# Inverted softmax sums of the large cross-attentions: FP32 spread against a three-part BF16 spread with a split on GpSimd

**Profiler page.** How to read it: one execution, slowest core, us unless ns; L and a number is a source line. 1 busy time by engine, 2 the same in 40 slices (tenths; PEclk the granted TensorE clock), 3 DMA queues, 4 the chain that set the end, 5 groups by cost and what they waited for, 6 DMA issues and landing times. The chain is left out here.

```text
span 4857.9 us, 72084 instructions
## 1 busy us (share of the span) xinstructions
PE 3994.1 (82%) x24476; PEld 2122.8 (44%) x24476; DVE 2709.5 (56%) x6288; ACT 1798.6 (37%) x2747; POOL 991.8 (20%) x971
## 2 busy tenths in 40 slices
PE   5767799999986659999977787787668699999994
PEld 2334344444445533444434555544334344444442
DVE  5655666656645546666635544334546555555546
ACT  2254244444432114555533320123445244444433
POOL 5846222221200021111103200000026201001001
PEclk9889799999997758999988887687789699999996
DMA  1000110111000020000000000121000000000000
GB/s 41 0 6 1 34 36 26 29 31 31 26 29 5 8 24 11 11 11 11 8 21 1 3 0 2 22 55 30 16 9 1 34 21 20 20 29 20 20 17 7
DMA packets 121006, 88.27 MB, mean 18 GB/s; under 512 B 104734, under 2 KB 110174, under 8 KB 119774
## 3 DMA queue, kind: packets, MB, share of 16 engines
q1 hardware_dynamic: 120798, 85.55, 6.6%
HBM read 64.14 MB, written 20.86 MB: 17 GB/s over the span
## 5 line engine op out<-in xcount | busy, mean ns | idle before, releaser
L1956 DVE TENSOR_REDUCE L_cross_score_max_parts<-L_cross_scores 128x1 f32<-128x512 f32 (+1 forms) x1344 | 815.3, 652 | 562.1 <-PE L_cross_scores L2105 553.8
L2222 ACT ACTIVATE L_cross_expsT<-L_cross_scoresT 128x800 f32<-128x800 f32 x768 | 608.4, 835 | 741.8 <-PE L_cross_scoresT L2122 741.6
L2122 PE MATMUL L_cross_scoresT<-L_cross_q,L_cross_keys 64*128 64x400 f32 x3072 | 616.3, 510 | 32.5 <-DMA L_cross_q<-L_cross_max_by_tile 30.4
L2131 PE MATMUL L_cross_attended<-L_cross_expsT,L_cross_z 128*64 128x400 f32 x3072 | 600.1, 512 | 0.0
L2479 DVE TENSOR_REDUCE L_cross_score_max_parts<-L_cross_scores 128x1 f32<-128x512 f32 (+1 forms) x672 | 410.3, 652 | 208.8 <-PE L_cross_scores L2581 202.1
L2714 ACT ACTIVATE L_cross_expsT<-L_cross_scoresT 128x800 f32<-128x800 f32 x352 | 275.6, 834 | 281.3 <-PE L_cross_scoresT L2596 281.3
L2122 PEld LDWEIGHTS L_cross_scoresT<-L_cross_q,L_cross_keys 64*128 64x128 f32 x3072 | 284.8, 189 | 180.1 <-issue 65.0
L2105 PE MATMUL L_cross_scores<-L_cross_keys_half,L_cross_q_half 64*128 64x512 f16 (+1 forms) x1344 | 338.7, 378 | 28.4 <-DVE L_cross_score_max_parts L1956 18.7
L2131 PEld LDWEIGHTS L_cross_attended<-L_cross_expsT,L_cross_z 128*64 128x64 f32 x3072 | 186.5, 136 | 230.5 <-issue 185.7
L2105 PEld LDWEIGHTS L_cross_scores<-L_cross_keys_half,L_cross_q_half 64*128 64x128 f16 x1344 | 92.1, 93 | 433.2 <-DVE L_cross_score_max_parts L1956 298.0
L174 POOL TENSOR_TENSOR L_cross_x_norm_rstd<-L_cross_x_norm_var_eps,_cross_x_norm_minus_half 100x1 f32<-100x1 f32 x48 | 26.8, 558 | 946.0 <-DVE L_cross_x_norm_var_eps L147 946.0
(11 more groups left out here) (657 smaller groups left out, 6823.9 us busy)
## 6 DMA issues: line engine op xcount, KB each, us to landing
L_cross_keys_in_dram<-L_cross_keys SPq DMA_DIRECT2D x16, 768.0 KB, 3.5
L_cross_keys<-L_cross_keys_in_dram SPq DMA_DIRECT2D x16, 768.0 KB
L_cross_ctxT<-ctx_cols SPq DMA_DIRECT2D x32, 361.0 KB, 4.1
L_cross_ctx<-ctx_rows SPq DMA_DIRECT2D x32, 352.0 KB
L_cross_z_in_dram<-L_cross_z SPq DMA_DIRECT2D x16, 384.0 KB, 4.7
L_cross_z<-L_cross_z_in_dram SPq DMA_DIRECT2D x16, 384.0 KB
weights<-L_self_weights_in SPq DMA_DIRECT2D x2, 1218.0 KB, 6.7
weights<-L_experts_weights_in SPq DMA_DIRECT2D x1, 2306.5 KB, 9.2
```

The costliest lines, as they stand in the source:

```text
L1956: nc.vector.tensor_reduce(top3[:, at, k:k + 1], s_ps[s][:, 0:width], AX.X, ALU.max).then_inc(s_read.sem, 1)
L2122: last = nc.tensor.matmul(t_ps[n % 2][:, s, 0:GROUP], keys[i][on, c * 128:(c + 1) * 128], q[i][on, f * GROUP:(f + 1) * GROUP], start=True, ...
L2131: last = nc.tensor.matmul(o_ps[64 * s:64 * s + 64, 0:GROUP], z[i][:, c, 0, :], p[n % 4][:, s, :], start=(c == 0), stop=(c == STEPS_UNIT - 1))
L2222: nc.scalar.activation(p[n % 4][:, :, :], t_ps[n % 2][:, :, 0:GROUP], ACT.Exp, scale=scale).then_inc(exp_done.sem, 1)
```

**Timings so far.**

- median of three runs: 4859.39 us
- profiled execution, its time: 4859.67 us
- its span in the trace: 4857.9 us
- granted TensorE clock, mean over the span: 0.885
- TensorE matmul busy: 3994.1 us (82%)
- TensorE weight load busy: 2122.8 us (44%)
- VectorE busy: 2709.5 us (56%)
- ScalarE busy: 1798.6 us (37%)
- GpSimd busy: 991.8 us (20%)

**Task.**

```python
yn = ln(y, lny_g, lny_b)                  # context, 1444 x 64
q = einsum('btc,hcd->bhtd', xn, wq)
k = einsum('btc,hcd->bhtd', yn, wk)
v = einsum('btc,hcd->bhtd', yn, wv)
a = softmax(einsum('bhsd,bhtd->bhst', q, k) * D ** (-0.5), axis=-1)
o = einsum('bhst,bhtd->bhsd', a, v)
o = o.transpose(0, 2, 1, 3).reshape(x.shape[0], x.shape[1], H * D)
x_out = x + o @ li1_w + li1_b
```

**Change tried.** The spread matrix is stored three times, at rows 0, 32 and 64 of 72 rows, and copied once per stage into BF16. GpSimd splits the inverted sums into three BF16 parts (the rounded value, the rounded rest, the rounded rest of that) on those same rows, by six operations with a drain behind each, and the four spread products read BF16 operands of 72 rows where they read FP32 operands of 8 rows. TensorE waits for the split and no longer for the reciprocal. The bias is no longer a ninth product of the output projection: it is spread over 100 rows once per stage, and GpSimd adds it to Z after VectorE has written it. A semaphore of another stage is renamed to one that exists already.

```diff
@@ pack_cross_mha
+    thrice = np.zeros((72, 4 * 128), np.float32)
+    for part in range(3):
+        thrice[32 * part:32 * part + 8] = spread_of.reshape(8, 4 * 128)
...
@@ cross_mha_stage, GpSimd
             def prepare(b, i, after):
                 xnorm.power(pool, b)
+                if after:
+                    split_inverse(b - 2, 1)
                 if not reuse:
                     normalise_context(b, i, after)
...
+            def split_inverse(b, f, after=True):
+                unit = core.ones[0:UNIT_HEADS, 0:1].to_broadcast([UNIT_HEADS, T])
+                pool.wait_ge(inv_ready.sem, inv_ready.at(b, f))
+
+                if f == 1:
+                    pool.wait_ge(spread_made.sem, spread_made.at(b, 0))
+                elif after:
+                    pool.wait_ge(spread_made.sem, spread_made.at(b - 1, 1))
+                nc.gpsimd.tensor_tensor(inv16[0:8, :], inv[:, :], unit, ALU.mult)
+                pool.drain()
+                nc.gpsimd.tensor_tensor(rest[0][:, :], inv[:, :], inv16[0:8, :], ALU.subtract)
+                pool.drain()
+                nc.gpsimd.tensor_tensor(middle16[:, :], rest[0][:, :], unit, ALU.mult)
+                pool.drain()
+                nc.gpsimd.tensor_tensor(inv16[32:40, :], rest[0][:, :], unit, ALU.mult)
+                pool.drain()
+                nc.gpsimd.tensor_tensor(rest[1][:, :], rest[0][:, :], middle16[:, :], ALU.subtract)
+                pool.drain()
+                nc.gpsimd.tensor_tensor(inv16[64:72, :], rest[1][:, :], unit, ALU.mult).then_inc(inv_split.sem, 1)
+                pool.drain()
...
+            def add_bias(b):
+                pool.wait_ge(out_read.sem, out_read.at(b))
+                nc.gpsimd.tensor_tensor(sequence(Z, b), sequence(Z, b), bias_rows[:, :], ALU.add)
+                pool.drain()
+
             prepare(0, 0, False)
+            pool.wait_ge(small_copied.sem, small_copied.at(0, 2))
             def body(b, i, after, more):
                 if more:
                     prepare(b + 1, 1 - i, after)
+                elif after:
+                    split_inverse(b - 1, 1)
+                split_inverse(b, 0, after)
+                if after:
+                    add_bias(b - 1)
             turns(body)(pool)
+            split_inverse(NB - 1, 1)
+            add_bias(NB - 1)
@@ cross_mha_stage, VectorE, ahead of the first turn
+            nc.vector.tensor_copy(spread16[:, :, :].rearrange("p a c -> p (a c)"), w("spread_of_fourth"))
@@ cross_mha_stage, TensorE
             def spread(b, f):
-                pe.wait_ge(inv_ready.sem, inv_ready.at(b, f))
+                pe.wait_ge(inv_split.sem, inv_split.at(b, f))
                 for a in range(4):
-                    last = nc.tensor.matmul(m_ps[:, a * T:(a + 1) * T], spread_of[:, a, :], inv[:, :], start=True, stop=True)
+                    last = nc.tensor.matmul(m_ps[:, a * T:(a + 1) * T], spread16[:, a, :], inv16[:, :], start=True, stop=True)
                 last.then_inc(spread_made.sem, 1)
             def project(b):
                 pe.wait_ge(weighed.sem, weighed.at(b, 1))
                 for j in range(UNIT_HEADS):
-                    nc.tensor.matmul(m_ps[0:T, 0:C], onT[:, j // 4, j % 4, :], wvo[:, j, :], start=(j == 0), stop=False)
-                nc.tensor.matmul(m_ps[0:T, 0:C], core.ones[0:1, 0:T], bias_row[:, :], start=False, stop=True).then_inc(out_made.sem, 1)
+                    last = nc.tensor.matmul(m_ps[0:T, 0:C], onT[:, j // 4, j % 4, :], wvo[:, j, :], start=(j == 0), stop=(j == UNIT_HEADS - 1))
+                last.then_inc(out_made.sem, 1)
...
+                    nc.tensor.matmul(s_ps[1][0:T, 0:C], core.ones[0:1, 0:T], bias_row[:, :], start=True, stop=True).then_inc(small_made.sem, 1)
@@ cross_mha_stage, ScalarE, once per stage
+            nc.scalar.copy(bias_rows[:, :], s_ps[1][0:T, 0:C]).then_inc(small_copied.sem, 1)
```

More of the change, by code:

```diff
@@ L1676, in pack_cross_mha @@
             spread_of[s, a, a, s] = 1.0
-    return [("spread_of_fourth", spread_of.reshape(8, 4 * 128)), ("wq_by_dim", by_dim("wq")), ("wk_by_dim", by_dim("wk")), ("wv_by_dim", by_dim("wv")),
+    thrice = np.zeros((72, 4 * 128), np.float32)
+    for part in range(3):
+        thrice[32 * part:32 * part + 8] = spread_of.reshape(8, 4 * 128)
+    return [("spread_of_fourth", thrice), ("wq_by_dim", by_dim("wq")), ("wk_by_dim", by_dim("wk")), ("wv_by_dim", by_dim("wv")),
             ("wo_by_dim", w[p + "li1_w"].reshape(4, 128, C).transpose(1, 0, 2)), ("b_o", w[p + "li1_b"][None, :]),
@@ L1748, in cross_mha_stage @@
         inv = st.sb("sums_inv", [UNIT_HEADS, T])
+        inv16 = st.sb("sums_inv_parts", [72, T], BF16)
+        middle16 = st.sb("sums_inv_middle", [UNIT_HEADS, T], BF16)
+        rest = [st.sb(f"sums_inv_rest{k}", [UNIT_HEADS, T]) for k in range(2)]
+        spread16 = st.sb("spread_of_fourth_half", [72, 4, 128], BF16)
+        bias_rows = st.sb("bias_rows", [T, C])
         onT = st.sb("onT", [128, 2, 4, T])
@@ L1758, in cross_mha_stage @@
         tables_ready, weights_scaled = sem("tables_ready", 1, False), sem("weights_scaled", 1, False)
-        small_made, small_copied = sem("small_products_made", 2, False), sem("small_products_copied", 2, False)
+        small_made, small_copied = sem("small_products_made", 3, False), sem("small_products_copied", 3, False)
         job_made, job_copied, job_done = sem("job_made", JOBS), sem("job_copied", JOBS), sem("job_done", DONE)
@@ L1763, in cross_mha_stage @@
         top_ready, max_loaded = sem("max_ready", 2), sem("max_loaded", 32)
-        o_copied, sums_loaded, inv_ready = sem("o_copied", 2), sem("sums_loaded", 32), sem("inv_ready", 2)
+        o_copied, sums_loaded, inv_ready, inv_split = sem("o_copied", 2), sem("sums_loaded", 32), sem("inv_ready", 2), sem("inv_split", 2)
         spread_made, weighed = sem("inv_spread_made", 2), sem("attended_weighed", 2)
@@ L1875, in _ @@
             xnorm.constants(pool)
+            nc.gpsimd.memset(inv16[:, :], 0.0)
             for i in range(2):
@@ L2057, in _ @@
             wq, wo = (w(n).rearrange("d (g c) -> d g c", g=4) for n in ("wq_by_dim", "wo_by_dim"))
-            spread_of = w("spread_of_fourth").rearrange("p (a c) -> p a c", a=4)
             pe.wait_ge(weights_scaled.sem, weights_scaled.at(0))
@@ L2149, in _ @@
                     pe.wait_ge(small_copied.sem, small_copied.at(0, 1))
+                    nc.tensor.matmul(s_ps[1][0:T, 0:C], core.ones[0:1, 0:T], bias_row[:, :], start=True, stop=True).then_inc(small_made.sem, 1)
                 job(0, 0, k, (t_ps[0][:, 0, :], t_ps[0][:, 1, :], t_ps[1][:, 0, :], t_ps[1][:, 1, :], o_ps, m_ps)[k])
+            pe.wait_ge(small_copied.sem, small_copied.at(0, 2))
             for j in range(PAIRS[0]):
@@ L2231, in _ @@
                 job(0, 0, k, (t_ps[0][:, 0, :], t_ps[0][:, 1, :], t_ps[1][:, 0, :], t_ps[1][:, 1, :], o_ps, m_ps)[k], False)
+            act.wait_ge(small_made.sem, small_made.at(0, 2))
+            nc.scalar.copy(bias_rows[:, :], s_ps[1][0:T, 0:C]).then_inc(small_copied.sem, 1)
             def body(b, i, after, more):
@@ L3841, in local_stage @@
         sig = st.semaphore
-        zeros_ready, zeros_stored = sig("zeros_ready", 1, False), sig("zeros_stored", 16, False)
+        zeros_ready, zeros_stored = sig("tables_ready", 1, False), sig("zeros_stored", 16, False)
         xn_ready, xT_made, cols_ready, proj_made, proj_ready = (sig(n) for n in ("xn_ready", "xT_made", "x_cols_ready", "proj_made", "proj_ready"))
```

**Predicted.** TensorE was taken to set the pace: 37 us lost at 64 spreads, less 8 us for the bias, plus some 4 us at the stage ends, made 33 us slower, 4892 us, range 4835 to 4925, with chance 0.71 of slower.

**Effect.** Slower: a run takes 0.71% more time than it did.

| | before | after |
|---|---|---|
| median of six runs | 4861.17 us | 4899.39 us |
| lowest to highest | 4851.07 to 4874.58 us | 4887.15 to 4903.19 us |
| profiled execution, its span | 4857.9 us | 4895.3 us |
| granted TensorE clock, mean | 0.885 | 0.885 |

The medians differ by 38 us. The ratio is 1.0071, with a 95% interval of 1.0056 to 1.0085; taken of 4861 us that is 35 us slower, 27 to 41 us by the interval.

A forecast was written before the change was run, and what follows sets the result against it.

The forecast's parts named there:

- TensorE sets the pace in these stages: Over the first large cross-attention TensorE is busy 827 of 860 us; its own time and stalls count, other engines have idle time.
- The gap: Between the reciprocal's end and TensorE's arrival at the spread: 1.51 us and 1.87 us, into which GpSimd's split must fit.
- The chain: GpSimd's split between reciprocal and spread: six operations of 0.36 us, five drains of 0.14 us, 3.0 us with the semaphore.
- Stalls of 1.5 and 1.1 us: TensorE's waits for the split before each spread, 1.3 us on average; less 0.73 gained, 0.57 us lost, 64 times, 37 us.
- The BF16 spread costs 0.4 us: Four spread passes in place of eight taking 1.13 us: 0.73 us freed at each of 64 spreads, 47 us.
- The bias product: Two passes of the output projection, 0.25 us of weight loads, dropped from TensorE 32 times: 8 us saved.
- Stage ends: At the two stage ends the longer chain is open, adding some 4 us.
- GpSimd's bias additions are off the path: GpSimd's additions of the bias to Z were taken to cost no time.
- The sum: All terms over the two changed stages: 37 us lost at spreads, less 8 us bias, plus 4 us stage ends: 33 us slower.
- The strongest way to the other side: Split takes less than the gap, or later work makes the stall good: TensorE keeps 55 us, 4804 us; chance of faster 0.20.

**Why the prediction was right.**

The main cause of the 38 us: GpSimd's split takes 2.96 us from the end of the reciprocal to the spread, and TensorE, which runs its queue in order, arrives 1.5 to 1.9 us after the reciprocal and stands idle for the rest, at all 64 spreads. With the spread moved behind the next 1.56 us of TensorE's own work, and nothing else changed, TensorE's waits on the split fell from 89.7 to 11.9 us and the time from 4899 to 4822 us, below the 4860 us of the kernel before. With the split cut to one operation they were 6.8 us and the time 4807 us; the two stages together took 1695.6 us then and 1785.2 us with the whole split, 90 us more, of which the waits on the split are 83.

Point by point (a turn is one sequence in the stage, two spreads):

- *TensorE sets the pace in these stages, so its stalls count and other engines' work does not.* Right. All of the 150 us of added GpSimd work are there in the kernel with the moved spread, which is faster than the one before.
- *The gap: 1.51 and 1.87 us between the end of the reciprocal and TensorE's arrival.* Right; each was read from two rows and needed no model. In the changed kernel TensorE began to stand 1.58 and 1.92 us after the reciprocal.
- *The chain: six operations of 0.36 us and five drains of 0.14 us, 3.0 us with the semaphore.* Right: the operations took 0.34 to 0.37 us and the chain 2.96. The price came from rows of other sizes (400 and 4 columns) by a line through them. The Trainium skill, GPSIMD Engine Reference, section 3.1, gives about 2.6 cycles an element for two inputs; at the 1.2 GHz that the Trainium skill's Advanced Engine Details and Errata state under "GPSIMD Details" that would be 2.2 ns a column, an estimate. The traces show somewhat less at small sizes, above the 0.202 us of a two-input product of 4 columns: 0.366 us for the subtraction of 100 FP32 columns makes 1.7 ns a column, and 0.458 us for the addition of the bias over 128 columns makes 2.1; the measurement decides.
- *Stalls of 1.5 and 1.1 us, 1.3 on average.* Right: 1.38 and 1.12 us in two neighbouring units of the trace; the 89.7 us of waits less the two stage ends (5.9 each) is 1.26 us for each of the other 62.
- *The BF16 spread costs 0.4 us, so 0.73 us are freed.* The cost was put too high and the gain a little too low: it costs 0.28 us, the FP32 spread 1.06, and 0.78 us are freed. Four weight loads of 98 ns (the median) have taken the place of eight of 187 ns (they differ in rows too, 72 against 8). The Trainium skill, TensorE: Matmul & The Clock Gate, section "Weight-path perf modes", says that loads of 128 columns that aren't FP32 go about twice as fast; the trace agrees, with 98 against 187 ns.
- *The bias product: 8 us, from 0.25 us of weight loads.* Right in the runs: with this product left out of the kernel before and GpSimd adding the bias, it took 8.3 us less, with an interval of 5 to 18 us. By the trace it was put too low: TensorE was held 0.38 us by it, a turn became 0.40 us shorter, 13 us over 32, and the two stages together 9.9 us shorter.
- *Stage ends: 4 us, where the longer chain is open.* A little low. At each of the two stage ends TensorE waits 5.9 us for the spread where it waited 3.0; from the first reciprocal of the last sequence but one to the last write the stages grew by 2.9 and 2.7 us.
- *GpSimd's bias additions are off the path.* Right within the turns. At a stage end the last addition is the last write of Z and ends 0.5 us after VectorE's.

The sum was put at 33 us; the two stages grew by 29.1 us. A full turn grew by 0.76 us in the stage of layer 0 (from 53.13 to 53.88, means of 14 turns) and by 0.64 in that of layer 3 (from 52.19 to 52.83), 19.5 us over 28 turns. The terms above make 0.56 of that for a turn (twice 1.26 less 0.78, less 0.40); the other 0.1 to 0.2 us is not traced to a wait. The stage ends add 5.6 us, and 4.0 us lie ahead of the first reciprocals, which the prediction put at nothing; what makes them was not tried. So the mechanism and its main terms were right, and that the sum came so close has some luck in it: savings that were put too low stand against ends and beginnings that were put too low.

The median moved by 38 us. The 8 us of the profiled span that lie in other stages need no cause in the change: those stages, unchanged, took 13 us longer in the profiled run of the kernel with the bias part alone than in that of the kernel before. The 29 us are inside the interval of 27 to 41 us.

The strongest way to the other side was told as the split fitting into the gap, or later work making the stall good, at 4804 us. With one operation in place of six, which does fit, the kernel took 4807 us: the price of that case was right, its condition was not met.

**What to carry to other kernels.**

When work is taken from the busiest engine and given to an idle one, measure the gap between the moment when its input is ready and the moment when the busy engine comes for the result; the new chain has to fit into it, however idle the other engine is. If it doesn't fit, look for work of the busy engine that can go ahead of the wait: here swapping two blocks turned 38 us lost (4899 us) into 38 us gained (4822 us, against 4860 before). In a chain of short dependent operations on GpSimd the number of operations weighs more than their size: 100 columns took 0.35 us where 4 took 0.20, and each drain added 0.14, so by these rows about 0.34 of the 0.49 us of a step would be there at any size, an estimate.

**What the runs showed of the hardware.**

A stall can cost more than its length. The changed kernel with its FP32 spread products put back, behind the same wait for the split, took 4982 us, 83 us more than with BF16 products, where the longer products alone make 50. In one unit of it the granted clock fell to 0.64 as a mean of the 4.8 us behind the spread, between its two levels of 1.2 and 2.4 GHz, and eight attended passes took 2.05 us where they take 1.56. What TensorE did before the fall: it stood 1.38 us and then ran eight FP32 passes over 8 rows, 1.06 us. One unit earlier it stood 1.19 us, ran the same passes, and the clock stayed at 1.00. Of 14 full turns, five took the 55.4 to 55.6 us that the wait and the products make (53.88 and twice 0.78), six 56.4 to 56.9 and three 58.4 us.

The kernel before ran the same eight passes without the stall, and the changed kernel had the same stall followed by four BF16 passes over 72 rows; both had 1.00 as a mean from 700 to 1350 us, where the kernel with both had 0.97. So in these runs the clock fell in the midst of the stage only with the stall and the FP32 passes together, and then behind some of the spreads only. What decides behind which, and which trait of the passes matters, their number, type or rows, was not tried.
